# Macaron block with gated delta attention: the gate projection moved into the chunk loop, and the feed-forward layernorm folded into its matmul

## The chip, the cores and the metric

The kernel runs on one Trainium2 chip, on all 8 cores. Each core takes one of the 8 batch entries (8192 rows of 1024 floats), and no core talks to another. The metric is the device time in microseconds (us) of the slowest core. Engines are named as in the profile: PE is TensorE's matmul, PEld its weight load, DVE is VectorE, ACT is ScalarE, SP and POOL issue the DMAs.

## The reference

Three residual steps stand one behind the other: half a feed-forward, gated delta attention, half a feed-forward (the same weights).

```python
def _layernorm(x, axis=-1, eps=1e-5):
    m = jnp.mean(x, axis=axis, keepdims=True)
    v = jnp.var(x, axis=axis, keepdims=True)
    return (x - m) / jnp.sqrt(v + eps)
...
def _L0_ffn_ref(hidden_states, W, b, lora_down, lora_up, down_aux, up_aux):
    lilora_weight = up_aux @ (lora_up @ (lora_down @ down_aux))
    base = jnp.einsum('bsi,oi->bso', hidden_states, W) + b
    delta = jnp.einsum('bsi,oi->bso', hidden_states, lilora_weight)
    return base + ALPHA * delta
...
# attention: q, k, v by projection and a short convolution, beta and decay by projection
g = jax.nn.silu(x @ Wgate.T).reshape(Bb, Tt, H, D)
...
_, oT = jax.lax.scan(step, S0, (qT, kT, vT, bT, gT))     # delta rule, state 64 x 64 a head
o = oT.transpose(1, 0, 2, 3)
o = o * jax.lax.rsqrt(jnp.mean(o * o, axis=-1, keepdims=True) + 1e-05) * rms_w
y = (o * g).reshape(Bb, Tt, Cc) @ Wproj.T
...
x = x + 0.5 * _L0_ffn_ref(_layernorm(x, axis=-1), ...)
x = x + _L0_attn_ref(_layernorm(x, axis=-1), ...)
x = x + 0.5 * _L0_ffn_ref(_layernorm(x, axis=-1), ...)
```

## The kernel before

A core works through 16 segments of 512 rows. A segment is four row tiles of 128 rows, and the attention treats each tile as one chunk. All weights stay in SBUF as bf16; the feed-forward weight `wfT` holds W plus the low-rank product, times 0.5. Within a segment the order of the work is:

1. `ffn_apply` for four tiles (first feed-forward): `layernorm` gives a bf16 copy `hseg` of the normed tile. Its steps are a Square on ACT (L506), two reductions on DVE (L508 and L511), four operations on 128x1 statistics (L514 to L530) and the norm on DVE (L535). Then `transpose_src` makes `hf` through PE and `psH` (L545) with a copy on ACT for each half (L551). Then come 8 matmuls and a bias row into `psF`, the same into `psG` (L566, L572), and two additions onto `xseg` on DVE (L577).
2. Layernorm and transposes of four tiles into `h2f`.
3. Projections q, k, v (L635) and the small beta and decay projection, evicted by DVE (L653).
4. The gate projection for four tiles (L663): 8 matmuls into `psF`, 8 into `psG`, from each an Exp into `ebuf` (L669) and a Copy into `gbuf` (L674) on ACT; then a Ln (L679) and an Exp (L683) over the whole `ebuf` on ACT, and a product on DVE into `sgate` (L687), which keeps all four tiles.
5. The convolution, 56 operations on DVE (L697, L704), sums of squares, scan rows.
6. Per chunk `pre_gen`, which inverts a triangular matrix by powers (PE and ACT in turn: L957, L963, L973, L978, L984, ...), `seq_gen`, which carries the state, and `tail_gen`, which norms the output, multiplies it by the gate (16 operations on DVE, L837), transposes it and applies the output projection `wpT` in two halves through the one tile `psF` (L850, L856).
7. `ffn_apply` for four tiles (second feed-forward), and the store.

What sets the order: every operation is written down once, in program order, and each engine executes its own in that order. A wait is set from the tile names that an operation reads and writes; a PSUM tile is one name, and so is the whole `xseg` of a segment with its four tiles. `run_pair` takes generators and draws from each in turn up to its next `yield`, which is how chunk stages are interleaved:

```python
chunk_pre(0)
run_pair([pre_gen(0, 0), pre_gen(1, 0)])
for c in range(NT):
    run_pair([seq_gen(0, c), seq_gen(1, c), pre_gen(2, c), pre_gen(3, c)])
    run_pair([seq_gen(2, c), seq_gen(3, c)])
    if c + 1 < NT:
        chunk_pre(c + 1)
        run_pair([tail_gen(c), pre_gen(0, c + 1), pre_gen(1, c + 1)])
    else:
        run_pair([tail_gen(c)])
```

Below, the stage of the second line is the segment's *first chunk stage* (one a segment), and that with `tail_gen(c)` and two `pre_gen` is a *tail stage* (three a segment).

Of the kernel before, what the change touches and what calls it, by code (L numbers as in the profile page):

```python
# [252 lines left out]
def build_program(T=8192, stage=99):  # L253
# [48 lines left out]
    with es:  # L302
# [60 lines left out]
        Pc_ = [[sb(f"Pc{i}_{j}", [128, 128], BF16) for j in range(2)] for i in range(2)]  # L363
# [890 lines left out]
```

How the kernel before makes its waits and increments, by code:

```python
        def run_stream(eng_name, handle):  # L122
            watermark = {e: 0 for e in ENGINES}
            last_drain = -1
            last_emitted = -1
            for i in streams[eng_name]:
                o = self.ops[i]
                for e, v in sorted(o.waits.items()):
                    if watermark[e] < v:
                        handle.wait_ge(sems[e], v)
                        watermark[e] = v
                if o.drain_upto > last_drain and o.drain_upto <= last_emitted:
                    handle.drain()
                    last_drain = last_emitted
                instr = o.fn(handle)
                if o.label:
                    try:
                        instr.annotate(o.label)
                    except Exception:
                        pass
                last_emitted = i
                if o.inc_val is not None and o.eng not in ("sp", "gp"):
                    instr.then_inc(sems[eng_name], 1)
                elif o.eng in ("sp", "gp"):
                    instr.then_inc(sems[eng_name], 16)
            return watermark
# [1093 lines left out]
            @block.gpsimd  # L1240
            def _(e):
                run_stream("gp", e)
                if totals["gp"]:
                    e.wait_ge(sems["gp"], totals["gp"])
```

## Time and profile before

| | |
|---|---|
| median of 3 runs | 10716.85 us (10704.06 to 10725.54) |
| the profiled execution | 10718.66 us |
| its span, from the first to the last instruction on the slowest core | 10717.1 us |
| spans of the 8 cores | 10680.7 to 10717.1 us |
| busy: PE, PEld, DVE, ACT | 4473.0, 1894.6, 3361.4, 2911.3 us |
| share of the span | 42%, 18%, 31%, 27% |
| TensorE clock granted, mean of the core | 0.590 of full speed |
| DMA | 87.47 MB, mean 8 GB/s |

How to read it: no engine is busy for half of the span, and the DMA queues are nearly empty after the weights are loaded. So the time is the sum of chains in which one engine waits for another, and it is read from the timeline: when an instruction starts, how long it takes, and what its engine waited for. A granted clock of 0.50 is the lower of TensorE's two levels (1.2 GHz), 1.00 the higher (2.4 GHz); 0.81 is the higher one held back while many cores work.

### The profile page before, as it was taken

What the parts mean: (1) busy time and instruction counts of PE and PEld (TensorE: products, weight loads), DVE (VectorE), ACT (ScalarE), POOL (GpSimd) and SP (SyncE); (2) the same over time, 40 slices, a digit from 0 to 9 for tenths busy, and PEclk for the clock granted to TensorE, in tenths of its full rate; (3) what the DMA queues carried; (4) which work ended last, traced back from release to release, by engine and by line L of the source; (5) the groups of instructions that cost most, each with busy time, mean ns of one, the idle gap of its engine ahead of it and who ended that gap; (6) DMA issues with size and microseconds to landing.
All of it is one profiled execution on the core that took longest, in us unless ns stands there. A gap on an engine that the chain in (4) does not pass through costs nothing.

```text
span 10717.1 us, 83363 instructions; the slowest of 8 cores (10680.7 to 10717.1 us)
## 1 busy us (share of the span) xinstructions
PE 4473.0 (42%) x21684; PEld 1894.6 (18%) x21684; DVE 3361.4 (31%) x7534; ACT 2911.3 (27%) x7554; POOL 18.9 (0%) x29
## 2 busy tenths in 40 slices
PE   2444444444434444344443434444444444444434
PEld 0111211112111121111211112111111211112111
DVE  2333223332233332333233332323333233332232
ACT  1222223222232222222222222232222223222232
POOL 0000000000000000000000000000000000000000
PEclk8556555565655656556565555655656565565655
DMA  3000000000000000000000000000000000000000
GB/s 72 0 1 16 1 16 1 1 16 1 16 0 8 8 1 16 1 16 0 1 16 1 16 0 1 16 1 16 0 1 16 1 16 1 0 16 1 8 1 8
DMA packets 28771, 87.47 MB, mean 8 GB/s; under 512 B 5354, under 2 KB 7659, under 8 KB 28318
## 3 DMA queue, kind: packets, MB, share of 16 engines
q0 software_dynamic: 14016, 39.65, 1.2%
q1 hardware_dynamic: 14302, 42.49, 1.2%
q8 instruction: 197, 3.23, 0.1%
q14 instruction: 256, 2.10, 0.1%
HBM read 54.68 MB, written 33.55 MB: 8 GB/s over the span
## 4 chain that ended last, share of the span: by engine, by line
PE 36%; DVE 26%; ACT 18%; issue 13%; DVEq 3%; ACTq 2%; DMA 1%; POOL 0%; SPq 0%; POOLq 0%
PE psA L635 4%; PE psF L566 4%; PE psF L850 4%; PE psH L545 3%; DVE ogbuf L837 3%; PE psG L566 3%; DVE obuf L1159 2%; DVE qfm L704 2%; PE psB L1049 2%; DVEq L133 2%; DVE stats L511 2%; ACT hf L551 2%; ACT Mpow L984 2%; PE psC L1013 2%; DVE psB L1055 2%
## 5 line engine op out<-in xcount | busy, mean ns | idle before, releaser
L545 PE MATMUL psH<-iden,hseg 128*128 128x128 bf16 x1536 | 224.8, 300 | 1349.5 <-DVE hseg L535 1095.8
L1055 DVE SCALAR_TENSOR_TENSOR psB<-psB,colpk,maskA_s 128x512 f32<-128x512 f32 x256 | 194.2, 759 | 1672.4 <-PE psB L1049 1672.4
L566 PE MATMUL psF<-wfT,hf 128*128 128x512 bf16 x1024 | 452.1, 622 | 113.4 <-ACT hf L551 113.4
L506 ACT ACTIVATE sqbuf<-xseg 128x1024 bf16<-128x1024 f32 x192 | 202.5, 1055 | 1084.2 <-DVE xseg L577 854.4
L1159 DVE SCALAR_TENSOR_TENSOR obuf<-ointer,colpk,psE 128x64 f32<-128x64 f32 x1024 | 287.2, 280 | 597.8 <-ACT ointer L1153 525.1
L850 PE MATMUL psF<-wpT_s,hf 128*128 128x512 bf16 x1024 | 405.4, 567 | 117.6 <-DVE xseg L856 61.0
L551 ACT ACTIVATE hf<-psH 128x512 bf16<-128x512 f32 x384 | 229.7, 598 | 802.6 <-PE psH L545 802.6
L718 PE MATMUL psH<-sqbuf,selq_s 128*16 128x512 bf16 x128 | 75.0, 586 | 785.6 <-ACT sqbuf L714 785.6
L545 PEld LDWEIGHTS psH<-iden,hseg 128*128 128x128 bf16 x1536 | 133.6, 126 | 1450.9 <-issue 1450.9
L984 ACT ACTIVATE Mpow<-psC 128x256 bf16<-128x256 f32 x640 | 244.6, 382 | 505.6 <-PE psG L973 218.2
L577 DVE TENSOR_TENSOR xseg<-xseg,psF 128x512 f32<-128x512 f32 x128 | 88.1, 688 | 917.9 <-PE psF L572 910.4
L1061 ACT ACTIVATE decb<-psB 128x512 bf16<-128x512 f32 x256 | 153.0, 598 | 693.9 <-DVE psB L1055 693.9
L837 DVE SCALAR_TENSOR_TENSOR ogbuf<-obuf,oinv,sgate 128x64 bf16<-128x64 f32 x1024 | 290.7, 284 | 144.7 <-ACT oinv L830 67.6
L635 PE MATMUL psA<-h2f,wqT_s 128*128 128x512 bf16 x1024 | 274.2, 416 | 112.5 <-ACT qraw L642 98.4
L704 DVE SCALAR_TENSOR_TENSOR qfm<-qraw,cw,qfm 128x512 bf16<-128x512 bf16 x384 | 288.3, 751 | 31.7 <-issue 1.3
L566 PE MATMUL psG<-wfT,hf 128*128 128x512 bf16 x1024 | 292.1, 437 | 0.0
L856 DVE TENSOR_TENSOR xseg<-xseg,psF 128x512 f32<-128x512 f32 x128 | 88.1, 688 | 628.3 <-PE psF L850 471.6
L511 DVE TENSOR_REDUCE stats<-sqbuf 128x1 f32<-128x1024 bf16 x192 | 234.0, 1219 | 126.9 <-ACT sqbuf L506 126.0
L545 PE MATMUL psH<-iden,ogbuf 128*128 128x128 bf16 x512 | 74.9, 300 | 462.7 <-DVE ogbuf L837 408.7
L714 ACT ACTIVATE sqbuf<-qfm 128x512 bf16<-128x512 bf16 x128 | 80.8, 631 | 679.1 <-DVE qfm L704 582.5
L1028 ACT ACTIVATE Pc<-psC 128x128 bf16<-128x128 f32 x640 | 177.9, 278 | 251.9 <-PE psC L1018 180.9
L984 ACT ACTIVATE Mpow<-psG 128x256 bf16<-128x256 f32 x640 | 242.9, 380 | 5.6
(212 smaller groups left out, 9763.0 us busy)
## 6 DMA issues: line engine op xcount, KB each, us to landing
xseg<-x SPq DMA_DIRECT2D x16, 2048.0 KB
out<-xseg POOLq DMA_DIRECT2D x16, 2048.0 KB, 7.2
xseg<-ffn_WT SPq DMA_DIRECT2D x8, 512.0 KB
xseg<-wpT SPq DMA_DIRECT2D x8, 512.0 KB
wqT_s<-wqT POOLq DMA_DIRECT2D x1, 2048.0 KB, 18.5
wgT_s<-wgT POOLq DMA_DIRECT2D x1, 2048.0 KB, 17.7
wkT_s<-wkT POOLq DMA_DIRECT2D x1, 1024.0 KB, 10.6
wvT_s<-wvT POOLq DMA_DIRECT2D x1, 512.0 KB, 5.9
```

What stands on the lines that cost most here:

```text
L133: handle.drain()
L511: S.op("dve", lambda v: v.tensor_reduce(out=stats[:, 1:2], in_=sqbuf[:, :], axis=Ax.X, op=Alu.add), reads=(buf("sqbuf"),), writes=(buf("st ...
L545: S.op("pe", lambda t_, cb=cb, b=b: t_.matmul(out=psH[:, b * 128:(b + 1) * 128], lhsT=src_sb[:, cb * 128:(cb + 1) * 128], rhs=iden[:, :], ...
L551: S.op("act", lambda a, half=half: a.activation(out=dst_ap_fn(half), in_=psH[:, 0:512], func=Act.Copy), reads=(buf("psH"),), writes=(dst_b ...
L566: S.op("pe", lambda t_, cb=cb, nh=nh, pp=pp: t_.matmul(out=pp[:, 0:512], lhsT=hf[:, cb * 128:(cb + 1) * 128], rhs=wfT[:, cb * 1024 + nh * ...
L635: S.op("pe", lambda t_, wT_sb=wT_sb, cb=cb, mb=mb, width=width: t_.matmul(out=psA[:, 0:512], lhsT=wT_sb[:, cb * width + mb * 128: cb * wid ...
L704: S.op("dve", lambda v, raw_sb=raw_sb, fm_sb=fm_sb, mb=mb, j=j, cwo=cwo: v.scalar_tensor_tensor(out=fm_sb[:, mb * SEG:(mb + 1) * SEG], in0 ...
L837: S.op("dve", lambda v, h=h, c=c: v.scalar_tensor_tensor(out=ogbuf[:, h * 64:(h + 1) * 64], in0=obuf[:, h * 64:(h + 1) * 64], scalar=oinv[ ...
L850: S.op("pe", lambda t_, cb=cb, nh=nh: t_.matmul(out=psF[:, 0:512], lhsT=ogf[:, cb * 128:(cb + 1) * 128], rhs=wpT[:, cb * 1024 + nh * 512: ...
L984: S.op("act", lambda a, slot=slot: a.activation(out=Mpow[:, slot * 128:(slot + 2) * 128], in_=pow_ps[:, 0:256], func=Act.Copy), reads=(buf ...
L1055: S.op("dve", lambda v: v.scalar_tensor_tensor(out=psB[:, 0:512], in0=psB[:, 0:512], scalar=colpk[:, 28 + hk:29 + hk], in1=maskA[:, :], op ...
L1159: S.op("dve", lambda v, s=s, h=h: v.scalar_tensor_tensor(out=obuf[:, h * 64:(h + 1) * 64], in0=ointer[:, s * 64:(s + 1) * 64], scalar=colp ...
```

## The change

It has two main parts.

The gate projection leaves its own loop behind the projections. A generator `gate_gen(ct)` does one tile and is interleaved with the chunk stages: tile 0 with the first chunk stage, tile c+1 with the tail stage of chunk c. Both halves now go through `psF`. `sgate` becomes two tiles of one chunk each.

`ffn_apply` no longer calls `layernorm`. It casts the raw tile to bf16 (DVE), transposes it, squares the transposed tile (ACT), and sums values and squares with matmuls against a column of ones (`onescol`, 8 + 8 matmuls into one row of `psH`). From these rows it makes the negative mean and the inverse deviation as 1x128 rows. The mean enters the accumulation as one more one-row matmul per half (negative mean times `wbar`, the column sums of `wfT`, made once at the start). The inverse deviation is turned into a column by a one-row matmul and applied as the scalar of the last DVE operation. `hseg` and `hf` become two tiles each, taken in turn.

Besides, `obuf` and `ebuf` become bf16, `epack` one tile, the second `Pc` shares `P0`'s memory, and `selk` is dropped.

```diff
         def ffn_apply(seg, t, xb, tag):
-            layernorm(seg, t, xb, f"{tag}_{seg}_{t}")
-            transpose_src(hseg, buf("hseg"),
...
+            S.op("dve", lambda v: v.tensor_copy(out=hsegp[:, :], in_=xt),
+                 reads=(xb,), writes=(buf(bh),), label=f"cast_{tag}_{seg}_{t}")
+            transpose_src(hsegp, buf(bh),
...
+            S.op("act", lambda a: a.activation(out=sqbuf[:, :], in_=hfp[:, :],
+                                               func=Act.Square),
...
+            for cb in range(8):
+                S.op("pe", lambda t_, cb=cb: t_.matmul(
+                    out=psH[0:1, 256:384], lhsT=onescol[:, :],
+                    rhs=hfp[:, cb * 128:(cb + 1) * 128],
...
+            for cb in range(8):
+                S.op("pe", lambda t_, cb=cb: t_.matmul(
+                    out=psH[0:1, 384:512], lhsT=onescol[:, :],
+                    rhs=sqbuf[:, cb * 128:(cb + 1) * 128],
...
+                out=lb[0:1, 0:128], in_=psH[0:1, 256:384], func=Act.Copy,
...
+                out=lf[0:1, 0:128], in_=psH[0:1, 384:512], func=Act.Copy,
...
+            S.op("dve", lambda v, lb=lb, lf=lf: v.tensor_tensor(
+                out=lf[0:1, 128:256], in0=lb[0:1, 0:128], in1=lb[0:1, 0:128],
...
+            S.op("dve", lambda v, lf=lf: v.tensor_tensor(
+                out=lf[0:1, 0:128], in0=lf[0:1, 0:128], in1=lf[0:1, 128:256],
...
+                out=lf[0:1, 0:128], in_=lf[0:1, 0:128], func=Act.Ln,
...
+                out=lb[0:1, 128:256], in_=lf[0:1, 0:128], func=Act.Exp,
...
+            S.op("pe", lambda t_, lb=lb: t_.matmul(
+                out=psH[:, 240:241], lhsT=lb[0:1, 128:256], rhs=ones1[0:1, 0:1],
...
             for nh in range(2):
...
+                S.op("pe", lambda t_, nh=nh, pp=pp, lb=lb: t_.matmul(
+                    out=pp[:, 0:512], lhsT=lb[0:1, 0:128],
+                    rhs=wbar[0:1, nh * 512:(nh + 1) * 512], start=False, stop=True),
...
-                S.op("dve", lambda v, nh=nh, pp=pp: v.tensor_tensor(
...
+                S.op("dve", lambda v, nh=nh, pp=pp, xt=xt: v.scalar_tensor_tensor(
+                    out=xt[:, nh * 512:(nh + 1) * 512], in0=pp[:, 0:512],
+                    scalar=stats[:, p_ * 4:p_ * 4 + 1],
+                    in1=xt[:, nh * 512:(nh + 1) * 512],
...
-            for t in range(NT):
-                for nh in range(2):
-                    pp = psF if nh == 0 else psG
...
-                            label=f"gproj_{seg}_{t}_{nh}_{cb}")
...
+            def gate_gen(ct):
...
+                for nh in range(2):
+                    for cb in range(8):
+                        S.op("pe", lambda t_, cb=cb, nh=nh, ct=ct: t_.matmul(
+                            out=psF[:, 0:512], lhsT=h2f[:, cb * 512 + ct * 128: cb * 512 + (ct + 1) * 128],
...
+                        out=ebuf[:, nh * 512:(nh + 1) * 512], in_=psF[:, 0:512],
+                        func=Act.Exp, scale=cpool[:, 5:6]),
...
+                        out=gbuf[:, nh * 512:(nh + 1) * 512], in_=psF[:, 0:512],
+                        func=Act.Copy),
...
+                    yield
+                S.op("act", lambda a: a.activation(
+                    out=ebuf[:, :], in_=ebuf[:, :], func=Act.Ln, bias=cpool[:, 2:3]),
...
+                yield
+                S.op("act", lambda a: a.activation(
+                    out=ebuf[:, :], in_=ebuf[:, :], func=Act.Exp, scale=cpool[:, 5:6]),
...
+                yield
+                S.op("dve", lambda v, sg=sg: v.tensor_tensor(
+                    out=sg[:, :], in0=gbuf[:, :], in1=ebuf[:, :], op=Alu.mult),
...
+                yield
...
-            run_pair([pre_gen(0, 0), pre_gen(1, 0)])
+            run_pair([pre_gen(0, 0), pre_gen(1, 0), gate_gen(0)])
...
-                    run_pair([tail_gen(c), pre_gen(0, c + 1), pre_gen(1, c + 1)])
+                    run_pair([tail_gen(c), pre_gen(0, c + 1), pre_gen(1, c + 1),
+                              gate_gen(c + 1)])
```

How instructions move, at three places. First, PE in a feed-forward tile (every tile but the first looks like this). Before; `iden` is the identity of the transposes, `bf_row` the bias:

```order
L545 MATMUL psH<-iden,hseg 128x128 [waits sem_dve]
L545 MATMUL psH<-iden,hseg 128x128 x3
L545 MATMUL psH<-iden,hseg 128x128 [waits sem_act]
L545 MATMUL psH<-iden,hseg 128x128 x3
L566 MATMUL psF<-wfT,hf 128x512 [waits sem_act]
L566 MATMUL psF<-wfT,hf 128x512 x7
L572 MATMUL psF<-bf_row,ones 128x512
L566 MATMUL psG<-wfT,hf 128x512 x8
L572 MATMUL psG<-bf_row,ones 128x512
```

And of the change, from the second half of the transposes on:

```order
L564 MATMUL psH<-iden,hseg 128x128 [waits sem_act]
L564 MATMUL psH<-iden,hseg 128x128 x3
L591 MATMUL psH<-hfr,onescol_s 1x128 [waits sem_act]
L591 MATMUL psH<-hfr,onescol_s 1x128 x7
L598 MATMUL psH<-sqbuf,onescol_s 1x128 [waits sem_act]
L598 MATMUL psH<-sqbuf,onescol_s 1x128 x7
L632 MATMUL psH<-ones,lnrb 128x1 [waits sem_act]
L645 MATMUL psF<-wfT,hfr 128x512 x8
L651 MATMUL psF<-bf_row,ones 128x512
L656 MATMUL psF<-wbar,lnrb 128x512
L645 MATMUL psG<-wfT,hfr 128x512 x8
L651 MATMUL psG<-bf_row,ones 128x512
```

The 16 main matmuls stand behind the sums and behind the one-row matmul that makes the column. Second, ACT in a tail stage. Before (`oinv` is the output norm, `Mpow` holds the powers):

```order
L815 ACTIVATE sqbuf<-obuf 128x1024
L947 ACTIVATE decb<-psB 128x128 [waits sem_dve] x2
L824 ACTIVATE oinv<-oinv,cpool_s 128x16 [waits sem_dve]
L830 ACTIVATE oinv<-oinv,cpool_s 128x16
L963 ACTIVATE Mpow<-psC 128x128 [waits sem_pe]
L963 ACTIVATE Mpow<-psG 128x128 [waits sem_pe]
L551 ACTIVATE hf<-psH 128x512 [waits sem_pe] x2
```

And of the change:

```order
L1037 ACTIVATE decb<-psB 128x128 [waits sem_dve] x2
L877 ACTIVATE ebuf<-psF,cpool_s 128x512 [waits sem_pe]
L882 ACTIVATE gbuf<-psF 128x512
L877 ACTIVATE ebuf<-psF,cpool_s 128x512 [waits sem_pe]
L882 ACTIVATE gbuf<-psF 128x512
L914 ACTIVATE oinv<-oinv,cpool_s 128x16 [waits sem_dve]
L888 ACTIVATE ebuf<-ebuf,cpool_s 128x1024
L920 ACTIVATE oinv<-oinv,cpool_s 128x16
L1053 ACTIVATE Mpow<-psC 128x128 [waits sem_pe]
L1053 ACTIVATE Mpow<-psG 128x128 [waits sem_pe]
L893 ACTIVATE ebuf<-ebuf,cpool_s 128x1024
L570 ACTIVATE hfr<-psH 128x512 [waits sem_pe] x2
```

Five gate operations now stand ahead of the second `oinv` operation. Third, PE in the first chunk stage. Before, ahead of the first squaring (`psB` takes the masks, `psC` and `psG` the powers of two heads' groups):

```order
L930 MATMUL psB<-kfm 128x128 [waits sem_dve]
L936 MATMUL psB<-rows2h,selrow_s 128x128
L936 MATMUL psB<-rows2l,selrow_s 128x128
L957 MATMUL psC<-iden,Mtb 128x128
L957 MATMUL psG<-iden,Mtb 128x128 [waits sem_dve]
```

And of the change:

```order
L1020 MATMUL psB<-kfm 128x128 [waits sem_dve]
L1026 MATMUL psB<-rows2h,selrow_s 128x128
L1026 MATMUL psB<-rows2l,selrow_s 128x128
L871 MATMUL psF<-wgT_s,h2f 128x512 x8
L871 MATMUL psF<-wgT_s,h2f 128x512 [waits sem_act]
L871 MATMUL psF<-wgT_s,h2f 128x512 x7
L1047 MATMUL psC<-iden,Mtb 128x128
L1047 MATMUL psG<-iden,Mtb 128x128 [waits sem_dve]
```

Both halves of the gate stand ahead of the matmuls into `psC` and `psG`, and the second half waits for ACT. In the tail stages PE has the same rows at the same place.

## Rows read from the trace of the kernel before

**Rows 1.** The page's chain of waits by engine (q: the engine's sequencer).
```profile
PE 36%; DVE 26%; ACT 18%; issue 13%; DVEq 3%; ACTq 2%; DMA 1%; POOL 0%; SPq 0%; POOLq 0%
```
**Rows 2.** Timeline, one feed-forward tile: start, us, engine, line, operation [idle before <-releaser].
```profile
182.82 1.22 DVE L508 TENSOR_REDUCE stats<-xseg 128x1 f32<-128x1024 f32 x1
...
185.70 0.22 DVE L520 SCALAR_TENSOR_TENSOR stats<-stats 128x1 f32<-128x1 f32 x1 [0.50 <-ACT stats L517]
186.02 0.39 ACT L525 ACTIVATE stats<-stats,cpool_s 128x1 f32<-128x1 f32 x1 [0.43 <-DVE stats L520]
...
186.89 0.81 DVE L535 TENSOR_SCALAR hseg<-xseg,stats 128x1024 bf16<-128x1024 f32 x1 [0.97 <-ACT stats L530]
187.85 0.58 PE L545 MATMUL psH<-iden,hseg 128*128 128x128 bf16 x4 [5.95 <-DVE hseg L535]
...
189.99 0.60 ACT L551 ACTIVATE hf<-psH 128x512 bf16<-128x512 f32 x1 [0.87 <-PE psH L545]
190.74 3.47 PE L566 MATMUL psF<-wfT,hf 128*128 128x512 bf16 x8 [0.88 <-ACT hf L551]
194.14 0.39 PE L572 MATMUL psF<-bf_row,ones 1*128 1x512 bf16 x1
...
196.82 0.69 DVE L577 TENSOR_TENSOR xseg<-xseg,psG 128x512 f32<-128x512 f32 x1 [1.45 <-PE psG L572]
```
**Rows 3.** Two windows: us, PE PEld DVE ACT POOL busy, PEclk, DMA.
```profile
190.74:194.21 3.47, 3.47 (x9) 1.08 (x9) 0.00 (x0) 0.00 (x0) 0.00 (x0) 0.53 0.00 0
194.45:196.35 1.90, 1.90 (x10) 0.77 (x9) 0.69 (x1) 0.00 (x0) 0.00 (x0) 1.00 0.00 0
```
**Rows 4.** Groups by form, whole span: count | busy us, mean ns | idle before, releasers.
```profile
L850 PE MATMUL psF<-wpT_s,hf 128*128 128x512 bf16 x1024 | 405.4, 567 | 117.6 <-DVE xseg L856 61.0 <-ACT hf L551 56.6
...
L704 DVE SCALAR_TENSOR_TENSOR qfm<-qraw,cw,qfm 128x512 bf16<-128x512 bf16 x384 | 288.3, 751 | 31.7 <-issue 1.3
...
L506 ACT ACTIVATE sqbuf<-xseg 128x1024 bf16<-128x1024 f32 x192 | 202.5, 1055 | 1084.2 <-DVE xseg L577 854.4 <-DVE xseg L856 128.1 <-DMA xseg<-x 101.7
...
L1055 DVE SCALAR_TENSOR_TENSOR psB<-psB,colpk,maskA_s 128x512 f32<-128x512 f32 x256 | 194.2, 759 | 1672.4 <-PE psB L1049 1672.4
...
L951 DVE TENSOR_TENSOR Mtb<-psB,decb 128x128 bf16<-128x128 f32 x256 | 74.7, 292 | 130.9 <-ACT decb L947 130.9
...
L679 ACT ACTIVATE ebuf<-ebuf,cpool_s 128x1024 f32<-128x1024 f32 x64 | 72.9, 1140 | 0.0
...
L493 DVE TENSOR_SCALAR wpT_s<-xseg,rmsc 128x1024 bf16<-128x1024 f32 x8 | 6.0, 753 | 30.3 <-DMA xseg<-wpT 30.3
```
**Rows 5.** Timeline, the gate loop of the first segment.
```profile
306.16 0.74 DVE L653 TENSOR_SCALAR srows<-psB,bbg_col 8x512 f32<-8x512 f32 x1 [46.40 <-PE psB L648]
...
315.58 0.69 ACT L669 ACTIVATE ebuf<-psF,cpool_s 128x512 f32<-128x512 f32 x1 [1.52 <-DVE sgate L687]
316.34 0.60 ACT L674 ACTIVATE gbuf<-psF 128x512 bf16<-128x512 f32 x1
...
317.08 3.47 PE L663 MATMUL psF<-wgT_s,h2f 128*128 128x512 bf16 x8 [2.52 <-ACT gbuf L674]
...
334.56 3.50 DVE L697 TENSOR_SCALAR qfm<-qraw,cw 128x512 bf16<-128x512 bf16 x8
```
**Rows 6.** Timeline, the first chunk stage of the first segment.
```profile
405.20 0.29 PE L957 MATMUL psC<-iden,Mtb 128*128 128x128 bf16 x1
...
406.06 0.27 ACT L963 ACTIVATE Mpow<-psC 128x128 bf16<-128x128 f32 x1
...
407.42 0.38 ACT L984 ACTIVATE Mpow<-psC 128x256 bf16<-128x256 f32 x1
```
**Rows 7.** Timeline, the first tail stage of the first segment.
```profile
479.76 0.29 PE L957 MATMUL psC<-iden,Mtb 128*128 128x128 bf16 x1
...
482.32 0.40 ACT L824 ACTIVATE oinv<-oinv,cpool_s 128x16 f32<-128x16 f32 x1 [1.61 <-DVE oinv L819]
...
483.29 5.66 DVE L837 SCALAR_TENSOR_TENSOR ogbuf<-obuf,oinv,sgate 128x64 bf16<-128x64 f32 x16 [1.07 <-ACT oinv L830]
```

More of the change, by code:

```diff
@@ L330, in build_program @@
         xseg = [sb(f"xseg{i}", [128, NT * C], F32) for i in range(2)]
-        hseg = sb("hseg", [128, C], BF16)
+        hseg_ = [sb(f"hseg{i}", [128, C], BF16) for i in range(2)]
+        hseg = hseg_[0]
         sqbuf = sb("sqbuf", [128, C], BF16)
         stats = sb("stats", [128, 8], F32)
-        hf = sb("hf", [128, 8 * 128], BF16)
-        ogf = hf
+        wbar = sb("wbar", [1, C], BF16)
+        lnrb = [sb(f"lnrb{i}", [1, 256], BF16) for i in range(2)]
+        lnrf = [sb(f"lnrf{i}", [1, 256], F32) for i in range(2)]
+        hf_ = [sb(f"hfr{i}", [128, 8 * 128], BF16) for i in range(2)]
+        hf = hf_[0]
+        ogf = hf_[0]
         h2f = sb("h2f", [128, 8 * 512], BF16)
@@ L349, in build_program @@
         rows2l = sb("rows2l", [28, SEG], BF16)
-        epack_ = [sb(f"epack{i}", [96, 128], F32) for i in range(2)]
+        epack_ = [sb("epack", [96, 128], F32)] * 2
         colpk_ = [sb(f"colpk{i}", [128, 32], F32) for i in range(2)]
@@ L362, in build_program @@
         Rw_ = [sb(f"Rw{i}", [128, 64], F32) for i in range(2)]
[L363 removed]
+        Pc_ = [[sb(f"Pc{i}_0", [128, 128], BF16), P0_[i]] for i in range(2)]
         ktm2 = sb("ktm2", [128, 128], BF16)
@@ L367, in build_program @@
         ointer = sb("ointer", [128, 256], F32)
-        obuf = sb("obuf", [128, C], F32)
+        obuf = sb("obuf", [128, C], BF16)
         oinv = sb("oinv", [128, 16], F32)
         gbuf = sb("gbuf", [128, C], BF16)
-        sgate = sb("sgate", [128, 4 * C], BF16)
-        ebuf = sb("ebuf", [128, C], F32)
+        sgate_ = [sb(f"sgate{i}", [128, C], BF16) for i in range(2)]
+        ebuf = sb("ebuf", [128, C], BF16)
         ogbuf = sb("ogbuf", [128, C], BF16)
@@ L586, in build_program @@
              writes=(buf("srcrows"),), label="memset_srcrows")
-        for i_ in range(2):
-            S.op("dve", lambda v, i_=i_: v.memset(epack_[i_][:, :], 0.0),
-                 writes=(buf(f"epack{i_}"),), label=f"memset_epack{i_}")
+        S.op("dve", lambda v: v.memset(epack_[0][:, :], 0.0),
+             writes=(buf("epack"),), label="memset_epack")
         S.op("dve", lambda v: v.memset(Sf32[:, :], 0.0),
```

164 lines of the change are left out of this document (104 added, 60 removed).

## The prediction, made before the changed kernel was run

> **What bounds the kernel now.** I read the chain of waits first [rows 1]: PE has 36% of it, DVE 26%, ACT 18%, sequencers and issue most of the rest. No engine is the bound; the time is a chain that hops between three engines, each of which takes its instructions in written order. So a change is worth what it does to that chain, and busy time says little. The timeline comes next, of the three places that the change touches: a feed-forward tile [rows 2], the gate loop [rows 5], and the chunk stages that take the gate in [rows 6, 7]. The reader is to see in [rows 5] that DVE is done with the projections at 306.16 + 0.74 = 306.90 and starts the convolution at 334.56, although nothing in the convolution needs the gate. In [rows 6, 7] PE's next matmul stands close behind the masks, and the first ACT operations of the squaring chain follow within a microsecond or three. The by-form groups [rows 4] give prices, the windows [rows 3] the clock.
>
> The sum is made against the profiled execution's 10718.66 us; the median of the runs is 1.8 us (0.02%) below, so a difference found here carries over.
>
> **Part A, the gate loop goes.** DVE's convolution moves up behind L653: 334.56 - 306.90 = 27.66 us a segment [rows 5]. All of it is on the path: ACT and PE wait for the convolution, and the gate's products are first used by the tail. 16 x 27.66 = -442.6 us. No queue of SP or POOL is passed; the gate issues no DMA.
>
> **Part B, the gate in the first chunk stage.** PE takes both halves between the masks and the matmul into `psC` that stood at 405.20 [rows 6], so the whole squaring chain waits. First half: 8 matmuls at the lower clock, 3.47 as in [rows 5] at 317.08, since only small matmuls stand ahead of it: 408.7. Then Exp after a hand-over of 0.11 (I take 0.10 to 0.15 for every hand-over, as 186.02 - 185.70 - 0.22 = 0.10 in [rows 2]). The Copy starts 0.75 after the Exp (316.34 - 315.58 = 0.76) and takes 0.60 [rows 5]: 410.2. The second half waits for it (0.14) because there is one `psF`. Its price is unseen: 3.47 if the clock stays low, 1.90 if it is raised [rows 3]. The nearest case is the output projection, also two halves through `psF` with a wait between. Its matmuls take 567 ns in the mean [rows 4], against 0.39 for 512 columns at the raised clock (L572 in [rows 2]), so most of them run low, second halves included. I take 3.2, near the low end, and keep both for the range: 413.5. Exp and Copy again 1.35 with the hand-over: 415.0. Then ACT's order decides: Ln 1.14 [rows 4], the two evictions L963 (0.27 each [rows 6], overlapped: 0.45), the last Exp 1.15, and only then L984. Sum 417.65 against 407.42 [rows 6]: +10.2 us. 16 x 10.2 = +163 us.
>
> **Part C, the gate in the tail stages.** The same two halves start at 479.76, where L957 stood [rows 7], and end at 488.1; Exp and Copy 489.5. Only then does ACT reach the `oinv` Ln that started at 482.32 (0.40). Behind it stand the gate's Ln (1.14) and the second `oinv` operation (0.40): 491.3, and DVE's 16 multiplications start at 491.4 instead of 483.29 [rows 7]. All that follows (transposes, output projection, the rest of the squaring chain) hangs on them: +8.1 us, 48 stages: +391 us. The gate's last Exp and its DVE product fall into the 5.66 us of the multiplications and the transposes behind them, and cost nothing there; without that cover they would add 1.15 and 1.23.
>
> **Part D, the feed-forward tile.** Tiles stay serial: the cast reads `xseg`, one name for four tiles, and stands on DVE behind the last addition. Before, matmuls start 190.74 - 182.82 = 7.92 after the tile begins [rows 2]. After, counted from the same point: cast 0.70 (0.753 for the same size with a scalar operand [rows 4], a little less without), hand-over 0.15, the transposes as before up to the second eviction (189.99 - 187.85 = 2.14): 2.99. Eviction 0.60, Square 1.05 [rows 4], hand-over, 8 sums of squares 1.0 (4 matmuls of 128 columns take 0.58 [rows 2] and one 0.29 [rows 6], so each further one adds 0.1 and 8 take 0.29 + 7 x 0.1); the plain sums fit beside the Square. 5.94. Two evictions of 1x128: between 0.27 (L963, [rows 6]) and 0.39 plus 128 columns (L525, [rows 2]), I take 0.38, together 0.66. Two DVE products, 0.29 each as L951 [rows 4]. Ln and Exp 0.40 each, and the one-row matmul. With five hand-overs the main matmuls start at 8.56: +0.64. The bounds of the unseen small steps are 0.1 each, some 0.6 to either side.
> Two more one-row matmuls of 512 columns: 0.43 apart at the low clock (3.47 / 8), 0.24 raised (1.90 / 8), I take 0.55 for both. The last DVE operation gets a scalar operand: 0.759 against 0.69 [rows 2, 4], +0.07. Sum +1.26, 128 tiles: +161 us.
>
> **The rest.** `wbar` (16 matmuls, two evictions) runs beside the load and folding of `wpT`, which hides it; uncovered it would be under 10 us once. `epack`, `Pc` and the `selk` load have no wait that ends later: 0. bf16 in `obuf` and `ebuf`: L704 has all operands in bf16 and still takes 751 ns for 512 columns [rows 4], the price of L1055 with floats (759). So I take 0 for the 16 multiplications.
> The Trainium skill (VectorE: DVE Perf Modes, What auto-detection actually checks) says that an operation whose tensors are all 16-bit with step one runs two elements a cycle. By that rule, an estimate, the multiplications would save 16 x 33 ns in 64 chunks, 34 us, and the total would be 10,957; L704's row speaks against it for this operation.
>
> **Sum.** 10718.7 - 442.6 + 163 + 391 + 161 = 10,991; I say 10,990 us. So the move of the gate costs 554 to save 443, because the in-order queues of PE and ACT put it into the middle of a chain.
>
> **Rivals.**
> *R1, the feed-forward runs at the raised clock.* PE now works through the statistics where it idled for 5.95 us before the transposes [rows 2], so the first half might start at 1.00 instead of 0.53 [rows 3]. For it: PE is busier. Against: the added matmuls are short, and 2.6 us of ACT and DVE steps lie before the main ones; in [rows 5] a half behind a wait of 2.52 us, in the middle of the gate loop, takes 3.47. Gain 3.47 - 1.90 = 1.57, some 1.4 a tile: -179, 10,812 us.
> The Trainium skill (TensorE: Matmul & The Clock Gate, What's actually happening) says that the throttled state is the default and that activity releases it; by that rule alone the tile would speed up, and the half at 317.08 shows that a wait of 2.52 us between dense matmuls can undo it.
> *R2, the gate hides in the chunk stages* (the other side). For it: PE and ACT wait while DVE makes its multiplications, 5.66 us a stage [rows 7]. If the gate fell wholly into such time, B and C would be 0: 10718.7 - 442.6 + 161 = 10,437, faster. It decides from B + C below 27.66 - 10.1 = 17.6 us a segment; I find 34.6. Against: both halves stand ahead of the chain's next matmul and ahead of `oinv` in their queues, whatever idles.
> *R3, tiles overlap.* With two `hseg` and `hf`, tile t+1 might be cast and transposed under the matmuls of tile t, hiding up to 5.4 us (190.74 to about 196.2 [rows 2]) in 96 tiles: -518, 10,473. Against: the one `xseg` name; the change would not do what two buffers suggest, and I hold that it does not.
> *R4, everything stays at the low clock.* With longer waits between PE's bursts, the second half of each tile (1.90 in [rows 3]) would cost up to 3.47: +1.57 in 128 tiles and +0.27 in 64 gates: 11,209.
>
> **How the numbers follow.** My forecast with its own spread (about 0.6 us a tile, 1.3 us a gate half: 10,890 to 11,100) has 72%, R1 with its partial forms 12%, R4 8%, R2 5%, R3 3%. The range, 10,800 to 11,110, takes in the forecast and R1. A measurement of this kernel tells 0.2% (21 us) from no change. Faster by more: R2 and R3, 8%. Within 0.2%: only a sum of many small errors, 2%. Slower: 90%.
>
> **What would show it.** In the profile after: the convolution starts under 1 us behind the beta and decay eviction; in the tail stages the second `oinv` operation starts some 8 us later than before; in the first chunk stage the first eviction of a squared pair (L984 before) comes about 10 us later; the main matmuls of a tile start 8.4 to 8.8 us after the cast. The forecast is wrong if the 16 multiplications do not wait for the gate's Ln, or if the first half of a tile's matmuls takes about 2 us.

## The result and the profile after

The changed kernel takes **11026.82 us** (median of 8 runs, 11024.85 to 11059.81), the kernel before beside it 10705.83 us (8 runs, 10703.44 to 10743.63). The ratio is **1.0296**, 95% interval 1.0283 to 1.0310: slower by some 320 us, where 10,990 us was forecast. The profiled execution took 11025.88 us, its span is 11024.3 us, 307 us more than before.

One thing about the trace of before bears on what follows. [rows 1 to 7] are of its core 4, which for 576 us of its span had a granted clock of 0.81, in many of its gate halves among others:

```profile
306.16:307.90 1.74, 1.74 (x8) 0.73 (x7) 0.74 (x1) 0.00 (x0) 0.00 (x0) 0.81 0.00 0
```

(A window: us; busy of PE, PEld, DVE, ACT, POOL; granted clock; DMA.) Cores 0 to 3 of before, which worked beside it, never had this clock in the profiled execution, nor had any core of the change. Where it moves a difference, cores 0 to 3 are given too.

The page's chain of waits of the changed kernel, by engine, answers to [rows 1]:

```profile
PE 41%; DVE 22%; ACT 18%; issue 13%; DVEq 3%; ACTq 2%; DMA 1%; POOL 0%; SPq 0%; POOLq 0%
```

PE's share went up by 5 points, DVE's down by 4: work on the chain went from DVE to PE, and the chain became longer. In the following timelines the columns are start, us, engine, line, operation, and in brackets the idle time before with its releaser. First the place where the gate loop was [rows 5]:

```profile
317.28 0.74 DVE L739 TENSOR_SCALAR srows<-psB,bbg_col 8x512 f32<-8x512 f32 x1 [40.82 <-PE psB L734]
317.95 3.48 DVE L748 TENSOR_SCALAR qfm<-qraw,cw 128x512 bf16<-128x512 bf16 x8
```

The convolution stands directly behind the beta and decay eviction. Second, the first chunk stage of the first segment [rows 6], and third, its first tail stage [rows 7]:

```profile
388.70 3.34 PE L871 MATMUL psF<-wgT_s,h2f 128*128 128x512 bf16 x8
...
393.64 1.89 PE L871 MATMUL psF<-wgT_s,h2f 128*128 128x512 bf16 x8 [1.59 <-ACT gbuf L882]
395.36 0.22 PE L1047 MATMUL psC<-iden,Mtb 128*128 128x128 bf16 x1
...
396.87 1.14 ACT L888 ACTIVATE ebuf<-ebuf,cpool_s 128x1024 bf16<-128x1024 bf16 x1
397.91 0.27 ACT L1053 ACTIVATE Mpow<-psC 128x128 bf16<-128x128 f32 x1
...
399.48 0.36 ACT L1074 ACTIVATE Mpow<-psC 128x256 bf16<-128x256 f32 x1
```

```profile
471.74 3.59 PE L871 MATMUL psF<-wgT_s,h2f 128*128 128x512 bf16 x8
...
476.93 3.57 PE L871 MATMUL psF<-wgT_s,h2f 128*128 128x512 bf16 x8 [1.59 <-ACT gbuf L882]
480.29 0.28 PE L1047 MATMUL psC<-iden,Mtb 128*128 128x128 bf16 x1
...
481.85 0.39 ACT L914 ACTIVATE oinv<-oinv,cpool_s 128x16 f32<-128x16 f32 x1
482.14 1.14 ACT L888 ACTIVATE ebuf<-ebuf,cpool_s 128x1024 bf16<-128x1024 bf16 x1
483.34 0.40 ACT L920 ACTIVATE oinv<-oinv,cpool_s 128x16 f32<-128x16 f32 x1
...
483.84 5.66 DVE L927 SCALAR_TENSOR_TENSOR ogbuf<-obuf,oinv,sgate 128x64 bf16<-128x64 bf16 x16 [9.64 <-ACT oinv L920]
```

The two gate halves stand ahead of the chain's matmul L1047, as the order showed. ACT takes the gate's Ln (L888) between the two `oinv` operations, and DVE idles for 9.64 us before its multiplications, where [rows 7] has 1.07.

Fourth, PE in two feed-forward tiles that follow each other (the first from its second half on), against [rows 2]:

```profile
189.35 3.59 PE L645 MATMUL psG<-wfT,hfr 128*128 128x512 bf16 x8
...
199.39 1.01 PE L598 MATMUL psH<-sqbuf,onescol_s 128*1 128x128 bf16 x8
203.16 0.16 PE L632 MATMUL psH<-ones,lnrb 1*128 1x1 bf16 x1 [2.76 <-ACT lnrb L627]
203.25 3.59 PE L645 MATMUL psF<-wfT,hfr 128*128 128x512 bf16 x8
206.78 0.60 PE L651 MATMUL psF<-bf_row,ones 1*128 1x512 bf16 x1
207.18 0.46 PE L656 MATMUL psF<-wbar,lnrb 1*128 1x512 bf16 x1
207.57 1.90 PE L645 MATMUL psG<-wfT,hfr 128*128 128x512 bf16 x8
```

And the four halves of the two tiles as windows (columns as above):

```profile
184.86:188.45 3.59, 3.59 (x10) 1.10 (x10) 0.16 (x1) 0.00 (x0) 0.00 (x0) 0.50 0.00 0
189.35:192.94 3.59, 3.59 (x10) 1.10 (x10) 0.75 (x1) 0.00 (x0) 0.00 (x0) 0.50 0.00 0
203.25:206.84 3.59, 3.59 (x10) 1.10 (x10) 0.16 (x1) 0.00 (x0) 0.00 (x0) 0.50 0.00 0
207.57:209.47 1.90, 1.90 (x10) 0.77 (x10) 0.75 (x1) 0.00 (x0) 0.00 (x0) 1.00 0.00 0
```

The reader is to see that one tile has both halves at clock 0.50 and the next has its second half at 1.00. This goes on, with a few skips, through the whole trace: of the 128 second halves exactly 64 take 3.59 us and 64 take 1.9 us. Before they lay between 1.9 and 3.0.

### The profile page after: what moved, and what is told of

It is laid out like the page before. It is cut to its first block, busy times and chain, and to the rows that moved or that the text cites. A ratio compares the mean times of both kernels' runs of the same rounds, so it can differ in the third digit from the quotient of the medians.

```text
span 11024.3 us, 88328 instructions; the slowest of 8 cores (11009.5 to 11024.3 us)
## 1 busy us (share of the span) xinstructions
PE 4938.4 (45%) x24132; PEld 2113.5 (19%) x24132; DVE 3083.3 (28%) x7533; ACT 2923.7 (27%) x7556; POOL 18.9 (0%) x29
## 4 chain that ended last, share of the span: by engine, by line
PE 41%; DVE 22%; ACT 18%; issue 13%; DVEq 3%; ACTq 2%; DMA 1%; POOL 0%; SPq 0%; POOLq 0%
PE psA L721 4%; PE psF L645 4%; PE psF L940 4%; PE psF L871 3%; PE psG L645 3%; DVE ogbuf L927 3%; PE psH L564 2%; DVEq L133 2%; DVE obuf L1249 2%; DVE qfm L755 2%; PE psB L1139 2%; ACT hfr L570 2%; ACT Mpow L1074 2%; PE psC L1103 2%; DVE psB L1145 2%
## 5 line engine op out<-in xcount | busy, mean ns | idle before, releaser
L570 ACT ACTIVATE hfr<-psH 128x512 bf16<-128x512 f32 x384 | 229.3, 597 | 1855.4 <-PE psH L564 1855.4
L940 PE MATMUL psF<-wpT_s,hfr 128*128 128x512 bf16 x1024 | 435.1, 602 | 117.1 <-DVE xseg L946 60.2
L645 PE MATMUL psF<-wfT,hfr 128*128 128x512 bf16 x1024 | 459.6, 630 | 0.0
L1249 DVE SCALAR_TENSOR_TENSOR obuf<-ointer,colpk,psE 128x64 bf16<-128x64 f32 x1024 | 287.2, 280 | 599.1 <-ACT ointer L1243 523.9
L927 DVE SCALAR_TENSOR_TENSOR ogbuf<-obuf,oinv,sgate 128x64 bf16<-128x64 bf16 x1024 | 290.7, 284 | 509.8 <-ACT oinv L920 434.4
L871 PE MATMUL psF<-wgT_s,h2f 128*128 128x512 bf16 x1024 | 384.3, 544 | 101.9 <-ACT gbuf L882 101.9
L645 PE MATMUL psG<-wfT,hfr 128*128 128x512 bf16 x1024 | 351.5, 505 | 0.0
L946 DVE TENSOR_TENSOR xseg<-xseg,psF 128x512 f32<-128x512 f32 x128 | 88.1, 688 | 627.9 <-PE psF L940 441.2
L661 DVE SCALAR_TENSOR_TENSOR xseg<-psF,stats,xseg 128x512 f32<-128x512 f32 x128 | 96.1, 751 | 540.1 <-PE psF L656 535.7
L1183 PE MATMUL psD<-Sbf,kfm 64*128 64x64 bf16 x256 | 53.1, 207 | 429.8 <-DVE Atb L1159 360.2
```

Source lines behind the costliest of these rows:

```text
L570: S.op("act", lambda a, half=half: a.activation(out=dst_ap_fn(half), in_=psH[:, 0:512], func=Act.Copy), reads=(buf("psH"),), writes=(dst_b ...
L645: S.op("pe", lambda t_, cb=cb, nh=nh, pp=pp: t_.matmul(out=pp[:, 0:512], lhsT=hfp[:, cb * 128:(cb + 1) * 128], rhs=wfT[:, cb * 1024 + nh * ...
L871: S.op("pe", lambda t_, cb=cb, nh=nh, ct=ct: t_.matmul(out=psF[:, 0:512], lhsT=h2f[:, cb * 512 + ct * 128: cb * 512 + (ct + 1) * 128], rhs ...
L927: S.op("dve", lambda v, h=h, c=c: v.scalar_tensor_tensor(out=ogbuf[:, h * 64:(h + 1) * 64], in0=obuf[:, h * 64:(h + 1) * 64], scalar=oinv[ ...
L940: S.op("pe", lambda t_, cb=cb, nh=nh: t_.matmul(out=psF[:, 0:512], lhsT=ogf[:, cb * 128:(cb + 1) * 128], rhs=wpT[:, cb * 1024 + nh * 512: ...
L1249: S.op("dve", lambda v, s=s, h=h: v.scalar_tensor_tensor(out=obuf[:, h * 64:(h + 1) * 64], in0=ointer[:, s * 64:(s + 1) * 64], scalar=colp ...
```

## The experiments

All were timed in three rounds beside the kernel before, and each ratio is to that one. "us against the change" is the difference of the two ratios times 10,710 where the runs are of different calls. Means over a trace's tiles or segments are of its profiled core.

**E1 and E2, each half of the change alone.** E1 is the change with `ffn_apply` of before:

```diff
         def ffn_apply(seg, t, xb, tag):
-            S.op("dve", lambda v: v.tensor_copy(out=hsegp[:, :], in_=xt),
...
+            layernorm(seg, t, xb, f"{tag}_{seg}_{t}")
...
```

> The changed kernel with the feed-forward tile of before (layernorm as it was); only the gate has moved. Theory (the two parts add, and each cost is set by where instructions stand in a queue): from the two traces the gate loop's removal gives -443 us, the first chunk stages +138, the tail stages +399, so this kernel is 94 us (0.9%) above before. Rival (the parts act on each other, for example through the clock that PE keeps): the difference is off 94 by more than 40 us. Rival that the move is a gain and only the feed-forward costs: below before.

Measured: 10787.03 us, ratio 1.0071 (1.0056 to 1.0086), +76 us. The convolution starts 27.7 us a segment earlier; the four stretches from one chunk's `colpk` copy to the next (the last to its multiplications) grow by 9.04, 9.15, 7.90 and 7.56 us, together 33.65. So the move of the gate alone is a loss, within 20 us of the 94 that were expected.

E2 is the change with the gate loop back in its place (and one `hseg`, one `hf`, to make room for the four tiles of `sgate`):

```diff
+            for t in range(NT):
+                for nh in range(2):
+                    pp = psF if nh == 0 else psG
...
-            run_pair([pre_gen(0, 0), pre_gen(1, 0), gate_gen(0)])
+            run_pair([pre_gen(0, 0), pre_gen(1, 0)])
...
```

> The changed kernel with the gate loop put back behind the projections, and with one hseg and one hf in place of two. Theory (tiles are serial, so the second buffers carry nothing): 225 us (2.1%) above before, the tile 1.76 us longer than before, as in the trace of the change. Rival (the two buffers let tiles overlap and so hide part of the cost): with one of each the tile is longer than in the change, by up to the 1.4 us of a transposed half. Rival (the change's tile is long only because of the moved gate's effect on the clock): the tile is near before's 15.3 us.

Measured: 10902.49 us, 1.0177 (1.0162 to 1.0192), +192 us. The tile takes 17.02 us, as in the change (17.05), so the second buffers are worth nothing. 76 + 192 is some 50 short of the whole. For 34 of them the traces show the reason: the gate loop that is still in E2 is shorter, on cores 0 to 3 24.89 us a segment against 27.00 before, x 16 = 34. Its matmuls are no faster there (408 ns in the mean, before 411). What is faster is its product on DVE, since E2 has the change's `ebuf` in bf16. The groups of the product, by form, before and in E2 (busy us, mean ns, idle before):

```profile
L687 DVE TENSOR_TENSOR sgate<-gbuf,ebuf 128x1024 bf16<-128x1024 bf16 x64 | 78.4, 1226 | 365.0 <-ACT ebuf L683 365.0
```

```profile
L773 DVE TENSOR_TENSOR sgate<-gbuf,ebuf 128x1024 bf16<-128x1024 bf16 x64 | 44.3, 692 | 359.5 <-ACT ebuf L769 359.5
```

The loop waits for this product in every tile (the Exp at 315.58 in [rows 5] idles 1.52 us and is released by it), and 4 x 0.53 = 2.1 us a segment is the difference found. It is a gain that the whole change can't have, since its loop is gone. The other 16 us stay open.

**E3, two banks for the gate halves.** The second half goes to `psA`, so it waits for nothing:

```diff
                 for nh in range(2):
+                    pp = psF if nh == 0 else psA
+                    pb = buf("psF") if nh == 0 else buf("psA")
...
```

> The changed kernel with the second half of the gate in psA, which is free there, so that PE does not wait for ACT between the halves (0.11 + 0.75 + 0.60 + 0.14 = 1.6 us in each of 64 stages). Theory (queue position, halves in line): about 100 us below the change, 60 to 180 as the second half meets one clock or the other. Rival (ACT's five gate operations are the cost, not PE's wait): within 20 us of the change.

Measured: 10821.60 us, 1.0104 (1.0088 to 1.0119), 206 us below the change, twice what was expected. The second half follows the first without a wait:

```profile
474.35 3.59 PE L873 MATMUL psF<-wgT_s,h2f 128*128 128x512 bf16 x8
477.73 2.71 PE L873 MATMUL psA<-wgT_s,h2f 128*128 128x512 bf16 x8
```

This gave what it should: from the `colpk` copy to the multiplications 11.42 us instead of 13.57, 48 x 2.15 = 103, and 1.68 us less in the first chunk stage, x 16 = 27. The rest is the output projection, which E3 does not touch. Its groups by form (busy us, mean ns, idle before), of the change and of E3:

```profile
L940 PE MATMUL psF<-wpT_s,hfr 128*128 128x512 bf16 x1024 | 435.1, 602 | 117.1 <-DVE xseg L946 60.2 <-ACT hfr L570 56.9
```

```profile
L942 PE MATMUL psF<-wpT_s,hfr 128*128 128x512 bf16 x1024 | 359.2, 515 | 117.1 <-DVE xseg L948 60.2 <-ACT hfr L570 56.9
```

It is busy for 435.1 - 359.2 = 76 us less. Of its 128 halves 55 take under 2 us, in the change 13. So bursts that were moved changed the clock of later ones.

**E4, the gate in another place of the queues.** The tail gates are drawn four turns later, in banks that are free there. As in E3 the two halves have a bank each:

```diff
-            def gate_gen(ct):
+            def gate_gen(ct, late=0):
+                for _ in range(late):
+                    yield
...
+                    pp = (psE if late else psF) if nh == 0 else psA
+                    pb = buf("psE" if late else "psF") if nh == 0 else buf("psA")
...
-                              gate_gen(c + 1)])
+                              gate_gen(c + 1, 4)])
```

> The changed kernel with the gate of the tail stages drawn four turns later, behind the output norm and the first squaring, and with its halves in psE and psA; the first chunk stage keeps its order but for psA. The same work, another place. Theory (place in the queue is the cost): the 16 multiplications start again about 6 us behind the masks as before instead of 13.6, and a tail stage costs about 3 us more than before instead of 8.3, mostly from the second half in front of the output projection's second half; some 250 us below the change, plus 25 from the first stage. Rival (the amount of PE and ACT work is the cost): no lower than the kernel with two banks.

Measured: 10677.31 us, 0.9968 (0.9956 to 0.9981), 351 us below the change with the same work (some 275 were expected), and 0.3% faster than before. E3 differs from it in the tail gates' place and first bank alone and is 206 below the change; so some 146 of the 351 come with the later place. The timeline of its first tail stage:

```profile
463.72 0.29 PE L1051 MATMUL psC<-iden,Mtb 128*128 128x128 bf16 x1
...
466.28 0.40 ACT L918 ACTIVATE oinv<-oinv,cpool_s 128x16 f32<-128x16 f32 x1 [1.62 <-DVE oinv L913]
466.75 0.40 ACT L924 ACTIVATE oinv<-oinv,cpool_s 128x16 f32<-128x16 f32 x1
...
467.26 5.67 DVE L931 SCALAR_TENSOR_TENSOR ogbuf<-obuf,oinv,sgate 128x64 bf16<-128x64 bf16 x16 [1.07 <-ACT oinv L924]
...
467.84 3.33 PE L875 MATMUL psE<-wgT_s,h2f 128*128 128x512 bf16 x8
```

The chain's matmul, both `oinv` operations and the multiplications go first, and the gate runs on PE beside the multiplications. From the `colpk` copy to the multiplications it is 5.96 us again (before 5.95); a tail stretch is 92.5 us, in the change 99.5, before 91.0.

**E5, the gate under the convolution** (kernel before, one edit: the four passes of the convolution, L697 and L704, are written one behind each gate tile, and the DVE product of that tile behind them):

```diff
             for t in range(NT):
...
-                S.op("dve", lambda v, t=t: v.tensor_tensor(
-                    out=sgate[:, t * C:(t + 1) * C], in0=gbuf[:, :], in1=ebuf[:, :],
...
-            for j in range(4):
+                j = t
...
+                S.op("dve", lambda v, t=t: v.tensor_tensor(
+                    out=sgate[:, t * C:(t + 1) * C], in0=gbuf[:, :], in1=ebuf[:, :],
...
```

> The kernel before with one edit: the gate loop keeps its place on PE and ACT, but the convolution's four DVE passes are written between its tiles, pass j behind the gate of tile j and ahead of its DVE product. So the convolution starts behind the beta and decay eviction, and the gate runs beside it. Theory (the 27.7 us of the gate loop are only DVE's queue order): 27.7 less three products of about 1.3 = 23.8 us a segment, 380 us below before. Rival (the gate needs DVE, ACT and PE in turn and slows the convolution, or the convolution the gate): under 200 us below before.

Measured: 10320.61 us, 0.9634 (0.9620 to 0.9648), -388 us. The timeline of DVE in the first segment:

```profile
301.41 0.74 DVE L653 TENSOR_SCALAR srows<-psB,bbg_col 8x512 f32<-8x512 f32 x1 [41.23 <-PE psB L648]
302.08 3.48 DVE L691 TENSOR_SCALAR qfm<-qraw,cw 128x512 bf16<-128x512 bf16 x8
...
308.67 1.23 DVE L706 TENSOR_TENSOR sgate<-gbuf,ebuf 128x1024 bf16<-128x1024 bf16 x1 [0.78 <-ACT ebuf L683]
309.81 6.65 DVE L698 SCALAR_TENSOR_TENSOR qfm<-qraw,cw,qfm 128x512 bf16<-128x512 bf16 x8
```

The convolution starts at once, as in the change, and from its start to the first `colpk` copy it is 71.96 us instead of 67.78. So the gain that the change was after is there, at a price of 4.2 us a segment, beside work on DVE that uses neither PE nor ACT.

**E6, the tiles overlapped** (kernel before; a name for each tile of `xseg`, and the layernorm of tile t+1 written ahead of the additions of tile t), and **E7**, E5 and E6 together:

```diff
-            layernorm(seg, t, xb, f"{tag}_{seg}_{t}")
+            xb = xt_b(seg, t)
+            if t == 0:
+                layernorm(seg, 0, xb, f"{tag}_{seg}_0")
...
+            if t + 1 < NT:
+                layernorm(seg, t + 1, xt_b(seg, t + 1), f"{tag}_{seg}_{t + 1}")
...
```

> The kernel before with one name for each row tile of xseg, and the layernorm of tile t+1 written ahead of the two additions of tile t. The arithmetic is the same. Theory (tiles are serial because of the one name and of DVE's order, not for want of buffers): about 6 us less in three of four tiles, 96 in all x 6... 128 x 3/4 = 96 tiles, 580 us below before. Rival (hseg, hf and sqbuf, one of each, keep the tiles serial): within 50 us of before.

> The two edits before this one together, on the kernel before. Theory: they touch different stages and add, 960 us below before, some 9750 us. Rival: they meet on the clock or on a queue, and the sum falls short by more than 50 us.

Measured: E6 9925.52 us, 0.9283 (0.9250 to 0.9316), -783 us by the medians (580 were expected; by the ratio it is 768, as one of its four runs took 9987 us); E7 **9571.79 us**, 0.8936 (0.8923 to 0.8950), -1137 us, the fastest here and within 34 us of the sum of E5 and E6. In E6 the last addition of a tile follows that of the tile before by 7.46 us instead of 15.28; 96 x 7.8 = 751. E6 changes the names and the order together; neither was tried alone. The first eight matmuls fell from 3.53 to 2.76 us in the mean (of the 64 bursts with all their records); PE no longer waits out the statistics ahead of them. The timeline of E7 shows the overlap:

```profile
194.24 2.59 PE L571 MATMUL psG<-wfT,hf 128*128 128x512 bf16 x8
...
194.79 0.29 ACT L533 ACTIVATE stats<-stats,cpool_s 128x1 f32<-128x1 f32 x1
...
195.27 0.81 DVE L538 TENSOR_SCALAR hseg<-xseg,stats 128x1024 bf16<-128x1024 f32 x1 [1.34 <-PE psG L571]
...
197.07 0.40 PE L548 MATMUL psH<-iden,hseg 128*128 128x128 bf16 x4
...
199.68 1.89 PE L571 MATMUL psF<-wfT,hf 128*128 128x512 bf16 x8 [0.99 <-ACT hf L554]
```

The norm of the next tile (L538) falls under this tile's second half, and the transposes follow without a gap. The next first half starts 0.99 us behind them and takes 1.89 us.

**E8 and E9, the mean rows.** E8 is the change without its two mean rows (the mean's term is left out of the result). E9 keeps them and lets them open each accumulation, right behind the eviction of the mean:

```diff
+            for nh in range(2):
...
+                S.op("pe", lambda t_, nh=nh, pp=pp, lb=lb: t_.matmul(
+                    out=pp[:, 0:512], lhsT=lb[0:1, 0:128],
+                    rhs=wbar[0:1, nh * 512:(nh + 1) * 512], start=True, stop=False),
...
-                    rhs=wbar[0:1, nh * 512:(nh + 1) * 512], start=False, stop=True),
...
```

> The changed kernel without the two one-row matmuls per tile that carry the mean (the mean term is left out of the output). Theory that they cost their columns: 0.43 at the low clock and 0.24 to 0.43 in the second half, 0.7 to 0.85 us a tile, 90 to 110 us below the change, and the second half of every other tile stays at the low clock (3.59). Rival (the longer tile is what moved the clock's rise out of every other tile): the second halves are raised as in before (mean 2.28 instead of 2.75), and the kernel is 150 us or more below the change.

> The change with its two mean rows (the one-row matmuls of negative mean times column sums) moved: they open the accumulation of psF and psG, written right behind the eviction of the mean, where PE waits for ACT and DVE anyway, instead of standing behind the bias row of each half. Same work. Theory 'the rows cost their columns and their place': they leave the path, 0.43 us in the first half and 0.24 to 0.43 in the second, 128 x 0.75 = about 95 us below the change, 10,930 (10,900 to 10,960), and the second halves still alternate between 1.89 and 3.59 us. Rival 'what stands between the main matmuls decides when the clock rises': as in the run without mean rows the second eight matmuls come to about 2.2 us in the mean and none takes over 3.4; then 150 to 200 us below the change, 10,830 to 10,880. Third: no gain, if the Exp that has to wait for the rows (same tile name) gives it back: within 25 us of the change.

Measured: E8 10867.86 us, 1.0144 (1.0129 to 1.0159), 163 us below the change; E9 10881.09 us, 1.0152 (1.0137 to 1.0167), 154 below. The groups of the eight second matmuls, of the change, of E8 and of E9 (a few records of E8 are missing):

```profile
L645 PE MATMUL psG<-wfT,hfr 128*128 128x512 bf16 x1024 | 351.5, 505 | 0.0
```

```profile
L645 PE MATMUL psG<-wfT,hfr 128*128 128x512 bf16 x976 | 283.4, 438 | 6.0 <-issue 5.2
```

```profile
L653 PE MATMUL psG<-wfT,hfr 128*128 128x512 bf16 x1024 | 298.3, 444 | 0.0
```

Between the change and E9 the busy time fell from 351.5 to 298.3 us: 53 us of the 154 is the clock in the second halves. In neither E8 nor E9 does a second half take over 3.4 us. In the mean it takes 2.22 us (the 80 of E8 with all their records) and 2.33 us (2.75 in the change, 2.28 before). So the rival holds, in both: a row of 0.4 us behind each half costs its own time and, in every second tile, the rise of the clock in the second half. Why it is every second tile, no run here shows.

**E10, the column later.** The matmul that makes the column, and its copy, stand behind the first half:

```diff
-            S.op("pe", lambda t_, lb=lb: t_.matmul(
-                out=psH[:, 240:241], lhsT=lb[0:1, 128:256], rhs=ones1[0:1, 0:1],
...
             for nh in range(2):
...
+                if nh == 0:
+                    S.op("pe", lambda t_, lb=lb: t_.matmul(
+                        out=psH[:, 240:241], lhsT=lb[0:1, 128:256], rhs=ones1[0:1, 0:1],
...
```

> The change with one matmul and its eviction moved: the one-row matmul that turns the inverse deviation into a column (and the copy of the column on DVE) stands behind the first half's matmuls of the tile instead of ahead of them. Nothing that the 16 main matmuls read depends on the statistics. Theory 'the in-order queue of PE, not the statistics, put the chain on the path': two evictions 0.66, two products 0.6, Ln and Exp 0.8, the column 0.16 and hand-overs 0.5, some 2.7 us a tile, go beside the first half (4.4 us with its rows). Main matmuls start about 5.7 us after the cast instead of 8.44; 128 x 2.6 = about 330 us below the change, 10,690 (10,600 to 10,780). Rival 'the clock takes it back': with PE at work earlier every second half stays at the low clock (3.59): + 0.85 x 128 = 110, about 10,800. Rival 'the chain was hidden': within 50 us of the change.

Measured: 10466.06 us, 0.9763 (0.9746 to 0.9779): 571 us below the change, faster than before, and far more than expected. The timeline of E10, one tile:

```profile
194.06 1.01 PE L598 MATMUL psH<-sqbuf,onescol_s 128*1 128x128 bf16 x8
195.00 3.12 PE L636 MATMUL psF<-wfT,hfr 128*128 128x512 bf16 x8
...
198.50 0.16 PE L653 MATMUL psH<-ones,lnrb 1*128 1x1 bf16 x1
198.60 1.90 PE L636 MATMUL psG<-wfT,hfr 128*128 128x512 bf16 x8
...
199.05 0.75 DVE L662 SCALAR_TENSOR_TENSOR xseg<-psF,stats,xseg 128x512 f32<-128x512 f32 x1
```

The main matmuls follow the sums of squares at once, and the evictions, products, Ln and Exp run beside them. They start 5.5 us after the cast instead of 8.4 (-2.9, expected -2.7). Most of the rest is the clock: the first eight take 3.08 us in the mean (3.59 in the change), the second eight 1.94 (2.75). Together the tile falls from 17.05 to 12.58 us, 128 x 4.47 = 572.

## Why the prediction was right, point by point

**Direction and sum.** The forecast was +272 us to the profiled execution; the medians say +321. Measured in the two profiled cores: A -443, B +138, C +399, D +225, sum +319. On cores 0 to 3 of both traces, in the mean: -433, +139, +383, +231, sum +320; their spans differ by 324. The moves were read rightly from the order of the queues. That the place is the cause, E4 and E10 show: the same instructions give some 146 us back with the later place (E4 against E3), 206 with a second bank (E3), and 571 with the column behind the first half (E10).

**A, right.** 27.63 us a segment from the eviction to the convolution, now none: 16 x 27.7 = 443, as forecast. E1 has the same. (27.00 and 433 on cores 0 to 3, where no gate half of before ran at 0.81.)

**B, direction right, size 25 us too high.** The first eviction of a squared pair came 13.31 us after the `colpk` copy, before 4.67: +8.65, forecast +10.2. The failed step is "I take 3.2" for the gate's second half: in this stage it took 1.89 in all 16 segments, the low end of the two that were named.

**C, right in its chain, with some luck in the size.** +7.61 us to the multiplications, forecast +8.1, and +8.32 to the next `seq_gen`: 48 x 8.32 = 399, forecast 391 (383 on cores 0 to 3). The chain was as told: first half 3.59, wait 1.59, second half, Exp, the gate's Ln between the two `oinv` operations. E3 shows that the wait between the halves is a part (103 us); E4 that all of the delay ahead of the multiplications goes if the halves stand elsewhere. Two misses have opposite signs. The second half took 2.63 us in the mean of the tail stages, not 3.2. And the output projection's second halves, which the forecast left as they were, ran low (3.57 us) in all of chunks 0 to 2. In the group's mean of 602 ns against 567 [rows 4] this looks larger than it is, as core 4 of before had the lowest mean of its cores: cores 0 to 3 had 581 to 604, in the change 596 to 602.

**D, direction right, size 64 us too low.** The time to the main matmuls was forecast at 8.56 and is 8.44 from the cast. Behind that the forecast has 6.66 + 0.55 = 7.21 us from the first main matmul to the start of the last addition, where 6.66 is the mean over the tiles before and 0.55 is for "two more one-row matmuls ... I take 0.55 for both". It is 7.85: 128 x 0.64 = 82 us too little, less 15 for the 0.12 above. The two rows are not much more than was taken, 0.36 + 0.30 us in the mean (206.78, 207.18, 207.57 in the timeline: 0.40 each at the low clock). The step that failed is that the sum leaves the 16 main matmuls at their price of before: every second tile now runs its second half wholly at the low clock, 3.59 us, so that the second half takes 2.75 in the mean instead of 2.28, 128 x 0.46 = 59 us. E8 and E9 both bring it back, without and with the rows' work.

**The rivals.** R1 (first half at the raised clock): no, 3.4 to 3.6 us in all 128 tiles, 3.59 in the mean. The reason against it was right: a wait of 2.76 us lies directly ahead of the main matmuls (L632 above). E10 takes away this wait, and the first halves fall to 3.08 in the mean: R1's gain exists in part where the wait is gone. A short wait does not rule it out: in E7 a first half 0.99 us behind the transposes takes 1.89 us (199.68 above).
The Trainium skill (TensorE: Matmul & The Clock Gate, What's actually happening) has activity release the throttle. E10's mean agrees, and the change's row of 203.25 at 0.50, behind 2.76 us without work, does too.

R2 (the gate hides): no in the change, mostly yes in E4's tail stages (+1.3 us each) and in E5. So the condition that the prediction named, B + C below 17.6 us a segment, was a matter of the place and the banks and not of the work. R3 (tiles overlap through two buffers): no, E2 with one buffer has the same tile; E6 overlaps them with a name for each tile and another order of the statements, which is worth 783 us. R4 (all at the low clock): half true, for 64 of the 128 second halves; their 59 us are more than the whole miss of the two profiled cores, 319 - 272 = 47.

## What to carry to other kernels

Before moving work out of a loop into "gaps", read on every in-order engine what it will stand ahead of: the same gate work cost 537 us in front of a chain's next step (B + C), and 170 (E4, 16 x 10.6) with a bank for each half and only the first stage still having it there. In a folded layernorm let the statistics run beside the matmuls that do not need them; one instruction that waits in front of them undoes the fold. And when PE works in short bursts, price each burst at both clocks, because a row more or a wait more ahead of it can decide which of them it gets.
